# Expert stage: the high part of W1 streams both parts of x, halves added on VectorE, low part of W2 on GpSimd

### What is the reference?

```python
logits = h @ gate_w + gate_b
topv, topi = jax.lax.top_k(logits, TOPK)
gw = jax.nn.softmax(topv, axis=-1)
ew = jnp.sum(jax.nn.one_hot(topi, E, dtype=h.dtype) * gw[..., None], axis=1)
hid = jax.nn.relu(jnp.einsum('td,edf->etf', h, W1) + b1[:, None, :])
out_e = jnp.einsum('etf,efd->etd', hid, W2) + b2[:, None, :]
moe = jnp.einsum('etd,te->td', out_e, ew)
return x + moe.reshape(B, S, D)
```

### What was edited?

The first layer of a unit has two matmuls a chunk of 128 for three: the high part of W1 against both parts of x, 512 columns, into both halves of a bank, and the low part against the high part of x into the first half. ScalarE copies the second half to SBUF (`hc`), VectorE adds it, the first half and the bias (`hid`), ScalarE takes the relu into the high part, and VectorE makes the low part with the relu folded in. Both engines do a unit's second step after the first step of the next unit, the second layer comes three units later in place of two, and `hs` has four buffers. The low part of W2 is made on GpSimd, and the high part on VectorE at units 1 and 3 (before 2 and 4).

```diff
@@ -1179,16 +1179,17 @@
                 xs = sb("sorted_x", [P, 2, BT // P, D], stack=st)
                 x32 = sb("sorted_x_t32", [P, DC, BT], stack=st)
                 xT = sb("sorted_x_t", [P, 2, 2, DC, BT], F32R, stack=st)
-                RING = 3
-
-
-                HIGH_AT, X_AT, W2_AT, LOW_AT, LOW2_AT = (2, 3, 4, 5), (0, 1), (2, 4), (3, 5, 6, 7), (4, 6)
-                hid = sb("hid", [P, RING, BT], stack=st)
+                RING, BANKS = 4, 3
+
+
+                HIGH_AT, X_AT, W2_AT, LOW_AT = (2, 3, 4, 5), (0, 1), (1, 3), (3, 5, 6, 7)
+                hc = sb("hid_cross", [P, 2, BT], stack=st)
+                hid = sb("hid", [P, BANKS, BT], stack=st)
                 hs = sb("hid_s", [P, RING, 2, BT], F32R, stack=st)
                 yb = sb("y_cross", [P, 2, TT, D], stack=st)
                 ys = sb("sorted_y", [P, 2, TT, D], stack=st)
                 UNITS = NBLK * FT
-                s, every = semaphores(st, "w_in_0 w_in_1 x_in_0 x_in_1 w1_hi w1_lo w2_hi w2_lo xT_ps x32_ready xT_hi xT_lo hid_ps hid_ready "
+                s, every = semaphores(st, "w_in_0 w_in_1 x_in_0 x_in_1 w1_hi w1_lo w2_hi w2_lo xT_ps x32_ready xT_hi xT_lo hid_ps hc_ready hid_ready "
                                           "hid_hi hid_lo used y_cross y_ready y_stored_0 y_stored_1")
 
                 def loads_in(k):
@@ -1223,6 +1224,12 @@
                         for h in range(2):
                             sp.wait_ge(s[f"y_stored_{h}"], 16 * ((NBLK + 1 - h) // 2))
 
+                    @block.gpsimd
+                    def _(pool):
+                        for k in range(NBLK - 1):
+                            for n in range(2):
+                                w2_low(pool, k + 1, n, s["w2_hi"], 2 * k + n + 1, s["w2_lo"])
+
                     @block.tensor
                     def _(pe):
                         def turn(k):
@@ -1243,10 +1250,14 @@
                                     pe.wait_ge(s["w1_lo"], 4 * k - 2)
                             if f == FT // 2 and k:
                                 pe.wait_ge(s["w1_lo"], 4 * k)
-                            if u >= RING:
-                                pe.wait_ge(s["hid_ready"], u - RING + 1)
-                            product(pe, PS[:, u % RING, 0:BT], lambda a, c: w1s[:, k % 2, a, c, f * P:(f + 1) * P],
-                                    lambda a, c: xT[:, k % 2, a, c, :], DC).then_inc(s["hid_ps"], 1)
+                            if u >= BANKS:
+                                pe.wait_ge(s["hid_ready"], u - BANKS + 1)
+                            for c in range(DC):
+                                pe.matmul(PS[:, u % BANKS, :], w1s[:, k % 2, 0, c, f * P:(f + 1) * P], xT[:, k % 2, :, c, :],
+                                          start=c == 0, stop=False)
+                                ins = pe.matmul(PS[:, u % BANKS, 0:BT], w1s[:, k % 2, 1, c, f * P:(f + 1) * P],
+                                                xT[:, k % 2, 0, c, :], start=False, stop=c == DC - 1)
+                            ins.then_inc(s["hid_ps"], 1)
 
                         def outputs(u):
                             k, f = u // FT, u % FT
@@ -1265,13 +1276,13 @@
                             ins.then_inc(s["used"], 1)
 
                         turn(0)
-                        for u in range(UNITS + 2):
+                        for u in range(UNITS + 3):
                             if u < UNITS:
                                 hidden(u)
                                 if u % FT == 0 and u // FT + 1 < NBLK:
                                     turn(u // FT + 1)
-                            if u >= 2:
-                                outputs(u - 2)
+                            if u >= 3:
+                                outputs(u - 3)
 
                     @block.scalar
                     def _(act):
@@ -1293,19 +1304,22 @@
                             y = 3 + 2 * (k % 2)
                             act.activation(yb[:, k % 2], PS[:, y:y + TT, D:2 * D], ACT.Copy).then_inc(s["y_cross"], 1)
 
+                        def hid_high(u):
+                            if u >= RING:
+                                act.wait_ge(s["used"], u - RING + 1)
+                            act.wait_ge(s["hid_ready"], u + 1)
+                            act.activation(hs[:, u % RING, 0, :], hid[:, u % BANKS, :], ACT.Relu).then_inc(s["hid_hi"], 1)
+
                         for c in range(DC):
                             x_high(0, c)
                         for u in range(UNITS):
                             k, f = u // FT, u % FT
                             act.wait_ge(s["hid_ps"], u + 1)
-                            if u >= RING:
-                                act.wait_ge(s["hid_lo"], u - RING + 1)
-                            act.activation(hid[:, u % RING, :], PS[:, u % RING, 0:BT], ACT.Relu,
-                                           bias=b1c[:, k % 4, f:f + 1]).then_inc(s["hid_ready"], 1)
-                            if u >= RING:
-                                act.wait_ge(s["used"], u - RING + 1)
-                            act.wait_ge(s["hid_ready"], u + 1)
-                            act.activation(hs[:, u % RING, 0, :], hid[:, u % RING, :], ACT.Copy).then_inc(s["hid_hi"], 1)
+                            if u >= 2:
+                                act.wait_ge(s["hid_ready"], u - 1)
+                            act.activation(hc[:, u % 2, :], PS[:, u % BANKS, BT:2 * BT], ACT.Copy).then_inc(s["hc_ready"], 1)
+                            if u:
+                                hid_high(u - 1)
                             if f in HIGH_AT and k + 1 < NBLK:
                                 if f == HIGH_AT[0] and k:
                                     act.wait_ge(s[f"w_in_{(k - 1) % 2}"], 48 * loads_in(k))
@@ -1315,6 +1329,7 @@
                                 x_high(k + 1, X_AT.index(f))
                             if f == 2 and k:
                                 keep_cross(k - 1)
+                        hid_high(UNITS - 1)
                         keep_cross(NBLK - 1)
 
                     @block.vector
@@ -1332,13 +1347,24 @@
                                 dve.tensor_tensor(ys[:, k % 2, t, :], PS[:, 3 + 2 * (k % 2) + t, 0:D], yb[:, k % 2, t, :],
                                                   ALU.add).then_inc(s["y_ready"], 1)
 
+                        def hid_low(u):
+                            dve.wait_ge(s["hid_hi"], u + 1)
+                            dve.scalar_tensor_tensor(out=hs[:, u % RING, 1, :], in0=hid[:, u % BANKS, :], scalar=0.0,
+                                                     in1=hs[:, u % RING, 0, :].bitcast(F32), op0=ALU.max,
+                                                     op1=ALU.subtract).then_inc(s["hid_lo"], 1)
+
                         for c in range(DC):
                             x_low(0, c)
                         for u in range(UNITS):
                             k, f = u // FT, u % FT
-                            dve.wait_ge(s["hid_hi"], u + 1)
-                            dve.tensor_tensor(hs[:, u % RING, 1, :], hid[:, u % RING, :],
-                                              hs[:, u % RING, 0, :].bitcast(F32), ALU.subtract).then_inc(s["hid_lo"], 1)
+                            dve.wait_ge(s["hc_ready"], u + 1)
+                            if u >= BANKS:
+                                dve.wait_ge(s["hid_lo"], u - BANKS + 1)
+                            dve.scalar_tensor_tensor(out=hid[:, u % BANKS, :], in0=PS[:, u % BANKS, 0:BT],
+                                                     scalar=b1c[:, k % 4, f:f + 1], in1=hc[:, u % 2, :], op0=ALU.add,
+                                                     op1=ALU.add).then_inc(s["hid_ready"], 1)
+                            if u:
+                                hid_low(u - 1)
                             if k + 1 < NBLK:
                                 if f in W2_AT:
                                     if k and f == W2_AT[0]:
@@ -1347,14 +1373,12 @@
                                     w2_high(dve, k + 1, W2_AT.index(f), s["w2_hi"])
                                 if f - 1 in X_AT:
                                     x_low(k + 1, X_AT.index(f - 1))
-                                if f in LOW2_AT:
-                                    n = LOW2_AT.index(f)
-                                    w2_low(dve, k + 1, n, s["w2_hi"], 2 * k + n + 1, s["w2_lo"])
                                 for n in range(4):
                                     if LOW_AT[n] == f:
                                         w1_low(dve, k + 1, n, s["w1_hi"], 4 * k + n + 1, s["w1_lo"])
                             if f == 3 and k:
                                 keep_y(k - 1)
+                        hid_low(UNITS - 1)
                         keep_y(NBLK - 1)
                 clear(every)
 
```

### Where does the old version spend its time?

The page is one execution under the profiler, slowest core; times in us unless marked ns, Lnnn a source line. Parts: engine busy times, 40 slices in busy tenths (PEclk is TensorE's granted clock), DMA queues, the critical chain, the costliest instruction groups (busy, mean ns, idle before and its releaser), DMA issues. The chain is left out here.

```text
span 1290.7 us, 15597 instructions
## 1 busy us (share of the span) xinstructions
PE 990.9 (77%) x5353; PEld 735.1 (57%) x5353; DVE 707.4 (55%) x1472; ACT 560.7 (43%) x1132; POOL 159.8 (12%) x205
## 2 busy tenths in 40 slices
PE   3895997796999596889688699654359999999940
PEld 2684443685543485543477443253249889898830
DVE  4534851643761453583353584156338887878833
ACT  2232353332255232345322245230048888888820
POOL 3201000401000401000310100002700000000036
PEclk8897778797867898966798767755569999999975
DMA  5002000002000002000420000031536575665414
GB/s 163 1 1 84 1 2 17 16 0 83 1 1 1 33 0 83 0 1 1 146 74 1 16 2 2 32 116 49 195 115 232 183 239 200 210 224 187 163 62 150
DMA packets 80559, 99.59 MB, mean 77 GB/s; under 512 B 10538, under 2 KB 70134, under 8 KB 80502
## 3 DMA queue, kind: packets, MB, share of 16 engines
q1 hardware_dynamic: 73592, 90.07, 21.0%
q0 software_dynamic: 3072, 8.39, 2.0%
q10 hardware_dynamic: 3838, 0.42, 0.3%
HBM read 75.96 MB, written 22.54 MB: 76 GB/s over the span
## 5 line engine op out<-in xcount | busy, mean ns | idle before, releaser
L809 ACT ACTIVATE s_probs<-banks 128x512 f32<-128x512 f32 x256 | 137.2, 609 | 129.6 <-PE banks L742 129.0
L860 DVE TENSOR_REDUCE s_max_rows<-banks 128x1 f32<-128x512 f32 x256 | 161.9, 680 | 50.4 <-PE banks L703 48.9
L130 PE MATMUL banks<-sorted_x_t,w_s 128*128 128x256 f32 x1104 | 162.8, 284 | 2.5 <-DVE sorted_x_t L1324 2.5
L130 PEld LDWEIGHTS banks<-sorted_x_t,w_s 128*128 128x128 f32 x1104 | 145.6, 191 | 10.1 <-DVE sorted_x_t L1324 2.9
L1261 PE MATMUL banks<-w_s,hid_s 128*128 128x512 f32 x368 | 142.2, 408 | 8.7 <-DVE hid_s L1340 8.5
L703 PE MATMUL banks<-k_stack,q_stack 48*128 48x512 f32 x256 | 126.7, 600 | 17.5 <-DVE s_max_rows L860 13.0
L742 PE MATMUL banks<-q_stack,k_stack 50*128 50x512 f32 x256 | 119.1, 621 | 4.6 <-ACT s_probs L809 4.2
L1340 DVE TENSOR_TENSOR hid_s<-hid,hid_s 128x256 fp32r<-128x256 f32 x184 | 77.9, 423 | 59.6 <-ACT hid_s L1308 59.6
L1263 PE MATMUL banks<-w_s,hid_s 128*128 128x256 f32 x368 | 103.2, 281 | 0.0
L703 PEld LDWEIGHTS banks<-k_stack,q_stack 48*128 48x128 f32 x256 | 57.9, 240 | 75.8 <-DVE s_max_rows L860 46.9
L1303 ACT ACTIVATE hid<-banks,b_now 128x256 f32<-128x256 f32 x184 | 85.1, 463 | 23.6 <-PE banks L130 23.6
(11 more groups left out here) (186 smaller groups left out, 1418.5 us busy)
## 6 DMA issues: line engine op xcount, KB each, us to landing
w_raw<-in_L_ffn_W_dram SPq DMA_DIRECT2D x46, 1024.0 KB, 6.9
ctx<-in_ctx_dram SPq DMA_DIRECT2D x4, 1536.0 KB
sorted_in<-zeros SPq DMA_DIRECT2D x1, 5888.0 KB, 20.1
sorted_x<-sorted_in SPq DMA_DIRECT2D x23, 256.0 KB, 3.5
sorted_out<-sorted_y SPq DMA_DIRECT2D x23, 256.0 KB, 3.3
x_tokens<-in_x_dram SPq DMA_DIRECT2D x4, 512.0 KB
x_residual<-in_x_dram SPq DMA_DIRECT2D x4, 512.0 KB, 3.4
x_rows<-x SPq DMA_DIRECT2D x4, 512.0 KB, 3.4
```

The costliest lines, as they stand in the source:

```text
L130: ins = pe.matmul(out_ap, lhsT(a, k), rhs(b, k), start=first and n == 0, stop=last and n == 3 * k_chunks - 1)
L809: act.activation(pb[:, u % pe_ring, j % 4, :], bank(3 + j % 3), ACT.Exp, scale=SSCALE)\
L860: dve.tensor_reduce(mx[:, qt, h:h + 1], bank(i % 3), AX, ALU.max).then_inc(s["s_max"], 1)
```

### How fast was the old version?

| | before |
|---|---|
| median of 3 runs (lowest, highest) | 1291.77 us (1289.72, 1293.02) |
| profiled execution, its own time | 1292.41 us |
| its span | 1290.7 us |
| mean granted TensorE clock, of full speed | 0.815 |
| busy: TensorE / its weight loads | 990.9 / 735.1 us |
| busy: VectorE / ScalarE / GpSimd | 707.4 / 560.7 / 159.8 us |

### What did the forecast say?

The prediction took TensorE as the limit, 38.8 of 40 us busy; a loop 0.4 to 0.6 us over 12.3 adds 9 to 14 us over 23 blocks. It forecast 1303 us, 8 in 10 between 1288 and 1322.

### Faster or slower?

Slower: a run takes 5.3% more time than it did.

| | before | after |
|---|---|---|
| median | 1291.77 us | 1360.67 us (1357.86 to 1362.58, 3 runs) |
| ratio, 95% interval | | 1.0533 (1.0496 to 1.0570) |
| profiled execution / its span | 1292.41 / 1290.7 us | 1360.67 / 1358.9 us |
| busy: TensorE / VectorE | 990.9 / 707.4 us | 996.9 / 791.8 us |
| busy: ScalarE / GpSimd | 560.7 / 159.8 us | 540.0 / 275.7 us |

The kernel is 5.3% slower, 69 us, and the forecast of 1303 us (1288 to 1322) missed it. TensorE has the same work, VectorE is busy for 84 us more and GpSimd for 116 us more.

A forecast was written before the change was run, and what follows sets the result against it.

The forecast's parts named there:

- TensorE gains nothing from the new first layer: First layer on TensorE: two matmuls of 512 and two of 256 columns make the same 1,536 columns as six of 256.
- VectorE goes from 9.8 to 11.7 us a block: VectorE in the stage: -2.44 for subtractions, +3.87 for additions, +0.49 for low parts, +1.9 us a block in all.
- The additions came out as priced: VectorE: eight new additions from PSUM a block, at 0.48 us each like the old scalar_tensor_tensor of that size.
- VectorE waits 0.7 us a block for the last outputs: VectorE's high copy of W2, now at unit 1, waits in order for the old block's last outputs, now after unit 2.
- the loop gets 0.4 to 0.6 us longer by it: Loop of a block: 12.7 to 12.9 us, 0.4 to 0.6 over the old 12.3.
- The loop was reckoned at 5.8 us: After the stall, VectorE work in a row takes about 5.8 us until unit 3's outputs; TensorE then needs 6.9 us.
- The old block had been read as 12.3 us: Stage of the old kernel: 273 matmuls in 40 us, at 84 a block, make a block 12.3 us.
- the 8.7 us of waits: TensorE's largest wait, for hid_s from VectorE; if the third unit of lag gives it back, the kernel takes 1284 us.
- GpSimd sharing the memory may add some: GpSimd's sharing of memory may add some time beyond the 9 to 14 us; no size given.
- pure relief of 2.44 us a block for VectorE: VectorE loses two 1.22 us subtractions a block to GpSimd, counted as -2.44 us.
- The forecast that it would be slower: Whole kernel: slower given a chance of 0.70, faster 0.15, within 0.3% 0.15.
- The loss of 9 to 14 us: Whole stage: a loop 0.4 to 0.6 us longer a block costs 9 to 14 us over 23 blocks.

### Why the prediction missed

**The main cause.** The change moved two subtractions a block (256 rows, worked on in 8 units), 1024 columns each, from VectorE to GpSimd. GpSimd needs 2.62 us for one, and a VectorE instruction with two inputs in SBUF that starts meanwhile is held until GpSimd is done: at 256 columns it ends 0.28 us after. In the changed kernel that met the low part of the hidden values twice a block, 44 times, 1.88 us for 0.41: 65 us more on VectorE. TensorE stood waiting for this low part for 73.1 us; with the subtractions left out it waited 12.8 us and the kernel took 1294.94 us, ratio 1.0002 (0.9989 to 1.0014), against 1360.67 us with them. With GpSimd filling the same memory with zeros instead, busy for 138 us in place of 115, the kernel took 1296.29 us. The old kernel with nothing changed but this move took 1350.48 us, against 1293.83 us for the old kernel beside it.

This is what the Trainium skill states on its page "SBUF — State Buffer", section "Who interferes with whom": a VectorE instruction with two SBUF inputs contends with a GpSimd instruction that reads SBUF, not with one that only writes it, and one with at most one SBUF input, outside the two-port modes, doesn't contend. The section "SBUF: two separate sides" of the page adds that whichever starts first keeps the shared pair of ports for its whole instruction and the other fully blocks. The runs agree in each part: held at 1.88 us under a subtraction, not held at 413 ns under a memset, and the addition with one input in PSUM not held at 473 ns.

**That TensorE gains nothing from the new first layer held, nearly.** Two matmuls of 512 and two of 256 columns for six of 256 take 0.697 us a unit for 0.715, where TensorE doesn't wait. That is 0.15 us a block.

**That VectorE goes from 9.8 to 11.7 us a block was too high, as a sum without stalls.** The additions came out as priced, 473 ns for 484. The low part in its new form took 413 to 417 ns, not 484, since the price was that of another instruction with a PSUM input; that is 0.5 us of the sum. Without the subtractions on GpSimd, VectorE was busy for 10.9 us a block, against 10.2 in the old kernel. The rest of the difference is that the sum adds whole durations, while VectorE starts an instruction some 0.08 us before the one ahead of it has ended: an addition that starts at 1104.81 takes 0.47 us, and the next instruction starts at 1105.20. With six instructions a block more, that is 0.5 us. With the subtractions on GpSimd, VectorE was busy for 13.8 of 15.4 us a block, and the 2.9 us more are the stalls.

**That VectorE waits 0.7 us a block for the last outputs, and that the loop gets 0.4 to 0.6 us longer by it, held for the wait and not for the cost.** The wait was 0.91 us. With the copy that waits moved one unit later, and the low part of W2 left out in both kernels, it was gone and the kernel was about 20 us faster (1275.60 us, ratio 0.9846, against ratio 1.0002). But the forecast laid the cost on top of the old block, and there it didn't appear. The loop was reckoned at 5.8 us from the waiting copy to the outputs of unit 3 and 6.9 from there to the last outputs; without the stalls it measured 5.4 and 7.1, 12.52 in all. The old block had been read as 12.3 us from a count of matmuls in 40 us; measured from block to block it is 12.47. So the difference is 0.05 us a block. Without the wait the block is 11.57 us, with TensorE never idle. So the changed first layer and the third unit of lag (the second layer comes three units behind the first), with no W2 low part anywhere, had room of 0.9 us below the old block, and the wait used it up. How much of that room is the lag and how much is the 2.4 us of subtraction that VectorE no longer does isn't separated. It is 20 us over the stage, more than the 8.7 us of waits that the forecast counted on as the most that could be given back.

**"GpSimd sharing the memory may add some" is the step that failed.** It got no number and counted as a small remainder, and the move as pure relief of 2.44 us a block for VectorE. It was the whole result. Both stalls fall in the very stretch from the high copy of W2 to the outputs of unit 3, since each GpSimd subtraction starts right behind such a copy. That stretch took 5.4 us without the stalls and 8.3 with them, and the block 12.52 and 15.43: 2 x 1.47 = 2.9 us in both.

**The forecast that it would be slower came true, but by luck.** The loss of 9 to 14 us that it was built on didn't show: with GpSimd busy but reading nothing, so with the wait and the whole of the rest in place, the kernel took the old time, ratio 1.0007 (0.9998 to 1.0017). What made it 69 us slower was the term without a number. Leaving the subtractions on VectorE would not have made the change pay either: the changed kernel then took 1319.28 us, ratio 1.0197, 25 us over the old one, with VectorE busy for 38.9 of 40 us.

### What carries over to other kernels?

Work moved from VectorE to GpSimd is no relief if it reads SBUF while VectorE runs instructions with two SBUF inputs: price it as up to nearly one whole GpSimd instruction of stall for each time the two meet (up to 2.2 us of 2.5 here), and look whether the stalled result is what TensorE waits for next. An input in PSUM, or a GpSimd task that only writes, avoided it here; short GpSimd instructions soften it (1325.25 for 1360.67 us) and don't remove it. When a pipeline gets one unit deeper, every task placed behind "the last outputs of the block before" has to move a unit later too.

### What did the runs show of the hardware that was not expected?

- A GpSimd tensor_tensor of 1024 columns took 2.62 us in the mean, while VectorE needed 1.22 us. In the changed kernel the mean is of two kinds: 2.49 us for the 22 that began during a VectorE subtraction of 256 columns, 2.75 for the 22 that began during one of 512. Eight of 128 columns took 8 x 0.62 = 5.0 us, some of it spent waiting: the shortest single one took 0.45. A memset of 1024 columns took 0.956 us.
- How long after GpSimd a held VectorE instruction ends goes with its own size: 0.28 us at 256 columns (0.41 us if not held) in all 44 of the changed kernel, and 0.55 us at 512 (0.68 if not held) in all 22 of the old kernel with only the low part of W2 moved.
- The holding goes the other way as well. In the run with zeros, a copy of VectorE (1024 columns) and two memsets, one behind the other, stand in the timeline so:

```profile
1108.91 2.54 POOL L1234 MEMSET w_s<- 128x1024 f32 x2
...
1109.87 0.69 DVE L936 CAST w_s<-w_raw 128x1024 fp32r<-128x1024 f32 x1
```

  At 0.956 us each the second memset would begin just after 1109.87 and end near 1110.9; the two end at 1111.45, which is the copy's end at 1110.56 and some 0.9 us more. The copy keeps its 0.69 us and the memset waits for it. All 22 memsets that began during such a copy took 1.53 us and ended 0.9 us after it. With the subtraction cut into pieces, the 22 copies that began during a piece took 0.95 us, the other 22 0.69. The Trainium skill, page "SBUF — State Buffer", section "Who interferes with whom", says that a copy in a two-port mode and GpSimd exclude each other and that the order of issue decides who waits; both runs agree. That the copy is in such a mode is inferred from its time, 0.69 us beside the 1.22 us of a subtraction of that width.
